# Turning the FFN's rounded weights by transposing DMA transfers, not by TensorE through PSUM

**Trace summary.** The page is one execution under the profiler, slowest core; times in us unless marked ns, Lnnn a source line. Parts: engine busy times, 40 slices in busy tenths (PEclk is TensorE's granted clock), DMA queues, the critical chain, the costliest instruction groups (busy, mean ns, idle before and its releaser), DMA issues.

```text
span 349.8 us, 5234 instructions
## 1 busy us (share of the span) xinstructions
PE 325.4 (93%) x1886; PEld 298.0 (85%) x1887; DVE 262.5 (75%) x481; ACT 175.6 (50%) x288; POOL 178.8 (51%) x177
## 2 busy tenths in 40 slices
PE   0699999999999999999999999999999999998980
PEld 0698998888999999999999989999998888887640
DVE  4999899775477676958998477687768853698785
ACT  2932653343334355554334488777989833304500
POOL 6499794767777677300286446446476640000012
PEclk9999999999999999999999999999999999999997
DMA  7776736373635464853334540433053300000004
GB/s 303 251 239 242 262 109 209 121 243 120 197 105 182 142 195 130 298 219 116 125 123 148 154 131 0 107 105 88 25 162 106 120 2 0 1 2 0 2 13 167
DMA packets 18648, 46.01 MB, mean 132 GB/s; under 512 B 4048, under 2 KB 9024, under 8 KB 18624
## 3 DMA queue, kind: packets, MB, share of 16 engines
q1 hardware_dynamic: 14464, 38.69, 33.8%
q10 hardware_dynamic: 1952, 4.59, 4.0%
q0 software_dynamic: 2208, 2.42, 2.4%
HBM read 38.58 MB, written 3.96 MB: 122 GB/s over the span
## 4 chain that ended last, share of the span: by engine, by line
PE 79%; DVE 11%; POOL 4%; ACT 3%; issue 1%; DMA 1%; DVEq 0%; ACTq 0%; POOLq 0%
PE psum L479 22%; PE psum L481 21%; PE psum L480 21%; PE psum L618 5%; PE psum L583 2%; POOL w_lo L381 2%; PE psum L584 2%; PE psum L758 2%; DVE ffn_out L1371 1%; DVE pT_lo L1223 1%; DVE rows L1258 1%; DVE extremes L1269 1%; DMA rows<-x_rows 1%; DVE rows L1380 1%; DVE stats L1261 1%
## 5 line engine op out<-in xcount | busy, mean ns | idle before, releaser
L425 POOL DMA_INDIRECT layer<-staged x48 | 55.8, 1163 | 22.0 <-issue 10.7
L795 ACT ACTIVATE w_hi<-raw 128x1024 fp32r<-128x1024 f32 x56 | 58.6, 1054 | 16.6 <-PE psum L481 15.7
L479 PE MATMUL psum<-xT_hi,w_hi 128*128 128x384 f32 x192 | 65.0, 339 | 2.0 <-DVE xT_lo L1041 1.2
L480 PE MATMUL psum<-xT_lo,w_hi 128*128 128x384 f32 x192 | 64.7, 337 | 0.0
L481 PE MATMUL psum<-xT_hi,w_lo 128*128 128x384 f32 x192 | 64.7, 337 | 0.0
L998 DVE TENSOR_TENSOR w_lo<-raw,w_hi 128x1024 fp32r<-128x1024 f32 x38 | 50.5, 1336 | 11.0 <-ACT w_hi L795 10.7
L381 POOL TENSOR_TENSOR w_lo<-raw,w_hi 128x1024 fp32r<-128x1024 f32 x18 | 46.3, 2580 | 9.2 <-ACT w_hi L795 6.1
L451 POOL TENSOR_SCALAR probs<-probs,row_inv 128x384 f32<-128x384 f32 x48 | 27.3, 588 | 38.8 <-DVE row_inv L1092 38.8
L843 ACT ACTIVATE yT_hi<-psum,bias 128x384 fp32r<-128x384 f32 x24 | 14.0, 583 | 59.6 <-PE psum L481 59.6
L479 PE MATMUL psum<-yT_hi,w_hi 128*128 128x384 f32 x128 | 43.3, 338 | 0.0
L480 PE MATMUL psum<-yT_lo,w_hi 128*128 128x384 f32 x128 | 43.1, 337 | 0.0
(11 more groups left out here) (176 smaller groups left out, 711.2 us busy)
## 6 DMA issues: line engine op xcount, KB each, us to landing
raw<-weights SPq DMA_DIRECT2D x56, 512.0 KB, 3.6
ffn_raw<-w_gate_up ACTq DMA_DIRECT2D x6, 512.0 KB, 4.5
layer<-picked SPq DMA_DIRECT2D x3, 576.0 KB, 7.2
rows<-x_rows SPq DMA_DIRECT2D x3, 512.0 KB, 4.2
k_hi<-k_hi SPq DMA_DIRECT2D x16, 96.0 KB, 3.1
k_lo<-k_lo SPq DMA_DIRECT2D x16, 96.0 KB, 3.2
ffn_raw<-w_down ACTq DMA_DIRECT2D x4, 352.0 KB, 5.3
out_rows<-rows SPq DMA_DIRECT2D x5, 256.0 KB, 2.1
```

The source lines that it names most:

```text
L425: pool.indirect_dma_start(layers[g], bass.IndirectOffsetOnAxis(ap=staged[b][:, 0, g:g + 1], axis=0), staged[b][:, 1, g:g + 1], None).then_ ...
L479: pe.matmul(out_ap, a_hi, b_hi, start=first, stop=False)
L480: pe.matmul(out_ap, a_hi, b_lo, start=False, stop=False)
L795: act.activation(w_hi[:, r, :], raw[r][:], ACT.Copy).then_inc(hi_split, 1)
```

**Old kernel.**

- time, median of 3 runs: 351.52 us (351.32 to 352.11)
- the profiled execution: its time, its span: 351.5 us, 349.8 us
- PE busy, share of the span: 325.4 us, 93%
- DVE busy: 262.5 us, 75%
- ACT busy: 175.6 us, 50%
- POOL busy: 178.8 us, 51%
- chain that ended last: PE 79%, DVE 11%, POOL 4%, ACT 3%
- HBM read, written: 38.58 MB, 3.96 MB: 122 GB/s over the span

**Task.**

```python
x = x + _L0_gnn_ref(_layernorm(x, axis=-1), edge_index, edge_type_5, ...)
x = x + _L0_ffn_ref(_layernorm(x, axis=-1)[None], clip_x, clip_down, w_gate, w_up, w_down)[0]

# in _L0_gnn_ref (all weights 1024 x 1024)
q = x @ wq.T + bq;  k = x @ wk.T + bk;  v = x @ wv.T + bv
q2 = q @ wiq.T + biq;  k2 = k @ wik.T + bik;  v2 = v @ wiv.T + biv    # each split into 16 heads of 64
scores = q2 @ k2.T * scale + mask[None]
out = softmax(scores) @ v2                                            # heads joined again
return out @ wo.T + bo

# in _L0_ffn_ref: w_gate and w_up are 352 x 1024, w_down is 1024 x 352
def _weight_fake_quant(w):
    scale = jnp.max(jnp.abs(w), axis=1, keepdims=True) / QMAX
    return jnp.clip(_ste_round(w / scale), -QMAX - 1.0, QMAX) * scale
gate = jnp.einsum('bsh,ih->bsi', xq, _weight_fake_quant(w_gate))
up = jnp.einsum('bsh,ih->bsi', xq, _weight_fake_quant(w_up))
h = _act_fake_quant(silu(gate) * up, clip_down[0])
return jnp.einsum('bsi,hi->bsh', h, _weight_fake_quant(w_down))
```

**Modification.** The five turns on TensorE (L549 to L570) and the copies out of PSUM on ScalarE (`take_ffn`, L846) and VectorE (L1125) are gone. ScalarE's queue issues transposing transfers in their place, from `ffn_int` into `gate_upT` or `downT`: two for each gate and up job, of 128x1024 bf16 each, and four for each down job, of 128x384 each, 14 in all. The next job's load is issued behind them. For the down jobs the rounded rows lie 384 apart in `ffn_int`, not 352. The next rounding's last step waits for the earlier transposes to land. TensorE waits for all of them ahead of the FFN, and ScalarE and VectorE ahead of K2's results.

```diff
@@ -251,6 +251,10 @@
             c, m = n // NT, n % NT
             return slice(0, P), slice(4 * c, 4 * c + 4), slice(m * P, (m + 1) * P)
 
+        def turns_to(j):
+
+            return sum(2 if kind == "gate_up" else 4 for kind, _ in FFN_JOBS[:j + 1])
+
         def unit(p, i):
 
             return p * KT + i
...
@@ -534,9 +538,7 @@
                 u, r = unit(K2, c), c % RING
                 if half == 0:
                     pe.wait_ge(lo_split, u + 1)
-                    if c == 0:
-                        pe.wait_ge(ffn_ready, 10)
-                    elif c > 1:
+                    if c > 1:
                         pe.wait_ge(k2_ready, 2 * c if c > 2 else 2)
                 for k in range(half * KT // 2, (half + 1) * KT // 2):
                     if c == 0:
...
@@ -546,28 +548,6 @@
                                k == 0, k == KT - 1)
                 if half:
                     mm.then_inc(unit_done, 1)
-
-            def turn_ffn(j):
-
-                kind, t = FFN_JOBS[j]
-                pe.wait_ge(ffn_rounded, j + 1)
-                if j:
-                    pe.wait_ge(ffn_ready, 2 * j)
-                if kind == "gate_up":
-                    for g, b in enumerate((4, 7)):
-                        into = bank[b].bitcast(BF16)
-                        for k in range(KT):
-                            mm = pe.transpose(into[:, k * P:(k + 1) * P],
-                                              ffn_int[:, g * F + k * P:g * F + (k + 1) * P], ident_b[:])
-                else:
-                    for it in range(IT):
-                        into = bank[4 if it < 2 else 7].bitcast(BF16)
-                        w = min(P, I - it * P)
-                        for q in range(4):
-                            c = (4 * (it % 2) + q) * P
-                            mm = pe.transpose(into[0:w, c:c + P], ffn_int[:, q * I + it * P:q * I + it * P + w],
-                                              ident_b[:])
-                mm.then_inc(ffn_turned, 1)
 
             def scores(h):
                 e, c = h % 2, h // 2
...
@@ -592,20 +572,10 @@
                       start=True, stop=True).then_inc(dead_ready, 1)
             for i in range(KT):
                 v2_unit(i // RING, i % RING)
-                if i == 3:
-                    turn_ffn(0)
             for i in range(KT):
                 project_unit(Q, i)
-                if i == 0:
-                    turn_ffn(1)
-                if i == 4:
-                    turn_ffn(2)
             for i in range(KT):
                 project_unit(Q2, i)
-                if i == 0:
-                    turn_ffn(3)
-                if i == 4:
-                    turn_ffn(4)
             for i in range(KT):
                 project_unit(K, i)
 
...
@@ -733,6 +703,7 @@
                 pe.matmul(bank[TOP_BANKS[n]][:, n:n + 1], ones[0:1, :], top[0:1, 2 + n:3 + n], start=True, stop=True) \
                     .then_inc(top_all, 1)
 
+            pe.wait_ge(ffn_turned, 16 * turns_to(len(FFN_JOBS) - 1))
             for n in TURN_ORDER:
                 c, m = n // NT, n % NT
                 if n == 2:
...
@@ -843,18 +814,19 @@
                     ins = act.activation(yT_hi[:, i, :], bank[r][:, 0:N], ACT.Identity, bias=bias[:, BIAS[p], i:i + 1])
                 ins.then_inc(y_hi_ready, 1)
 
-            def take_ffn(j):
+            def turn_ffn(j):
 
                 kind, t = FFN_JOBS[j]
-                act.wait_ge(ffn_turned, j + 1)
-                into = bank[4].bitcast(BF16)
+                act.wait_ge(ffn_rounded, j + 1)
                 if kind == "gate_up":
-                    ins = act.activation(gate_upT[:, :, 0, t * P:(t + 1) * P], into.rearrange("p (k i) -> p k i", k=KT),
-                                         ACT.Copy)
+                    for g in range(2):
+                        act.dma_start_transpose(gate_upT[:, :, g, t * P:(t + 1) * P], ffn_int[:, g * F:(g + 1) * F]) \
+                            .then_inc(ffn_turned, 16)
                 else:
-                    ins = act.activation(downT[:, 0:2, 4 * t * P:4 * (t + 1) * P],
-                                         into.rearrange("p (t f) -> p t f", t=2), ACT.Copy)
-                ins.then_inc(ffn_ready, 1)
+                    for q in range(4):
+                        f = (4 * t + q) * P
+                        act.dma_start_transpose(downT[:, :, f:f + P], ffn_int[:, q * IT * P:(q + 1) * IT * P]) \
+                            .then_inc(ffn_turned, 16)
                 if j + 1 < len(FFN_JOBS):
                     load_ffn(j + 1)
 
...
@@ -1119,20 +1092,11 @@
                 steps[0] += tiles
                 dve.wait_ge(dve_step, steps[0])
                 if j:
-                    dve.wait_ge(ffn_turned, j)
-                dve.tensor_scalar(ffn_int[:, s], ffn_raw[:, s], -ROUND, None, ALU.add).then_inc(ffn_rounded, 1)
-
-            def take_ffn(j):
-
-                kind, t = FFN_JOBS[j]
-                dve.wait_ge(ffn_turned, j + 1)
-                into = bank[7].bitcast(BF16)
-                if kind == "gate_up":
-                    ins = dve.tensor_copy(gate_upT[:, :, 1, t * P:(t + 1) * P], into.rearrange("p (k i) -> p k i", k=KT))
-                else:
-                    w = I - 2 * P
-                    ins = dve.tensor_copy(downT[0:w, 2, 4 * t * P:4 * (t + 1) * P], into[0:w, 0:4 * P])
-                ins.then_inc(ffn_ready, 1)
+                    dve.wait_ge(ffn_turned, 16 * turns_to(j - 1))
+                into = ffn_int[:] if kind == "gate_up" else \
+                    ffn_int[:, 0:tiles * IT * P].rearrange("p (t i) -> p t i", t=tiles)[:, :, 0:I]
+                source = ffn_raw[:] if kind == "gate_up" else ffn_raw[:, s].rearrange("p (t i) -> p t i", t=tiles)
+                dve.tensor_scalar(into, source, -ROUND, None, ALU.add).then_inc(ffn_rounded, 1)
 
             def k2_tail(c):
                 for e, of in enumerate(HALVES):
...
@@ -1170,29 +1134,19 @@
                             .then_inc(v2_ready, 1)
                 if i == 1:
                     round_ffn(0)
-                if i == 3:
-                    take_ffn(0)
                 if i == 5:
                     round_ffn(1)
             for i in range(KT):
                 project_unit(Q, i)
-                if i == 0:
-                    take_ffn(1)
                 if i == 2:
                     round_ffn(2)
-                if i == 4:
-                    take_ffn(2)
                 if i == 6:
                     round_ffn(3)
             dve.wait_ge(residual_ready, NT)
             for i in range(KT):
                 project_unit(Q2, i)
-                if i == 0:
-                    take_ffn(3)
                 if i == 2:
                     round_ffn(4)
-                if i == 4:
-                    take_ffn(4)
 
             for i in range(KT):
                 project_unit(K, i)
...
@@ -1210,6 +1164,7 @@
                 if i in (2, 3, 4, 5):
                     pick(i - 2)
 
+            dve.wait_ge(ffn_turned, 16 * turns_to(len(FFN_JOBS) - 1))
             k2_tail(0)
             k2_tail(1)
             dve.wait_ge(mask_ready, 1)
...
```

More of the change, by code:

```diff
@@ L189, in gnn_ffn @@
         ffn_turned = sem("ffn_turned")
-        ffn_ready = sem("ffn_ready")
         v2_done = sem("v2_done")
@@ L900, in _ @@
                 if i == 3:
-                    take_ffn(0)
+                    turn_ffn(0)
             for i in range(KT):
@@ L904, in _ @@
                 if i == 0:
-                    take_ffn(1)
+                    turn_ffn(1)
                 if i == 4:
-                    take_ffn(2)
+                    turn_ffn(2)
             act.wait_ge(residual_ready, NT)
@@ L912, in _ @@
                 if i == 0:
-                    take_ffn(3)
+                    turn_ffn(3)
                 if i == 4:
-                    take_ffn(4)
+                    turn_ffn(4)
             for i in range(KT):
@@ L921, in _ @@
             act.activation(top[:, 16:18], clip[:, 0, :], ACT.Exp, scale=-1.0)
+            act.wait_ge(ffn_turned, 16 * turns_to(len(FFN_JOBS) - 1))
             k2_head(0)
```

**Estimate beforehand.** TensorE was taken to bound the kernel from V2 to Q2, the five turns standing in its chain of waits: 351.5 - 4.1 + 0.2 = 347.6 us, with a range of 346.8 to 361 us.

**Effect.** Run time went up by 0.75%.

The kernel became slower. Over 15 executions each, the median is 355.94 us (352.96 to 362.96) with the change and 352.11 us (351.3 to 353.44) before. The ratio is 1.0075, with a 95% interval of 1.0054 to 1.0096. Medians here are of all executions and ratios of the undisturbed ones alone, so the two need not agree to the last tenth.

The account below looks back on a forecast made before the run.

Parts of the forecast that it names:

- the 0.2 us left for small stalls: Allowance added to the forecast time for small stalls where the change acts: 0.2 us.
- what the turns were worth: TensorE's chain from V2 to Q2: removing five FFN weight turns takes 3 x 0.91 + 2 x 0.69 = 4.1 us off.
- the list of what the transposes could delay: ScalarE's queue: 14 transfers must not delay the next job's weight load (about 5 us remain) or the rounding (about 0.6 us).
- had room there: ScalarE and VectorE lose their PSUM evictions, but both had room, so that is worth nothing by itself.
- slow to issue: ScalarE's queue, within the slower case: slow issue was one possible reason for 9 us a pair, landing the load 4 us late.
- 2 to 4 us for a pair: Transposes on ScalarE's queue: a pair moves 0.5 MB, judged against a 1 MB load landing in 4.5 us; it fits.
- the way to slower: Transposes at 9 us a pair delay load, rounding and low part; TensorE waits 3 us in four jobs: 359 us; chance 0.36.
- one for one: VectorE's rounding before the low part: starting more than about 0.6 us late, it stalls TensorE by the same amount.

**Why the prediction was wrong.**

The forecast was 347.6 us, faster than before by the 4.1 us that the turns held on TensorE. The measured median was 355.94 us against 352.11 us before, ratio 1.0075. That lies within the stated 346.8 to 361 us, but on the other side of the kernel before. The step that failed is the 0.2 us left for small stalls, which rests on ScalarE issuing the transposes without delay to its own next work. Issuing them held ScalarE, and TensorE's waits and a lower clock came to 7.5 us in the profiled execution.

**The main cause: issuing the transposes holds ScalarE.** Nothing that stands behind a transpose in ScalarE's program started before it was issued. In the changed kernel one takes 1.2 to 2.4 us to issue, a job 2.7 to 6.7 us, and ScalarE paused up to 6.8 us ahead of the next high part of the weights. The low part on VectorE and TensorE's unit wait behind it. With the same transposes issued by SyncE at most some 2.5 us after the same moments the kernel took 351.09 us; with ScalarE made to wait for SyncE's issue it took 356.74 us. The hold is worth 5.7 us there, of the 355.94 - 348.76 = 7.2 us that the transposes cost on ScalarE's queue against a kernel without any. That is more than the net loss of 3.8 us. The pauses in that kernel were somewhat longer than in the changed one (up to 8.4 us), so 5.7 us is rather too high for the hold there.

**Right: what the turns were worth.** The prediction read from the chain of waits that five turns cost 3 x 0.91 + 2 x 0.69 = 4.1 us. With the transposes left out altogether the kernel ran at 348.76 us, a ratio of 0.9888, that is 3.4 to 3.9 us faster than before (2.8 us between the profiled spans, where the pace of a unit on TensorE differed as well). Issued by SyncE where its loads leave room, all 14 transposes gave 348.94 us.

**Wrong: the list of what the transposes could delay.** The prediction named two things, the FFN load behind them in the queue, and the rounding with the low part behind it. It left out the third, ScalarE's own next instruction. Of the evictions that fall away it said that ScalarE and VectorE "had room there", and it even thought of a queue "slow to issue", but let that delay the load alone. The room was real as an average, 50% busy, but a unit on TensorE lasts 4.2 us in that stretch (24 matmuls 0.176 us apart), and after a pause of 6.8 us in one piece the low part came 0.9 us too late for TensorE. The trace of before had a row that could mislead: there a pair of plain loads was issued in 0.94 us next to an ACTIVATE of 1.02 us on the same engine, which looks as if issues were free. But that ACTIVATE stands ahead of the loads in ScalarE's program; the high part behind them started only at 70.07 us, after their issue had ended at 69.97 us.

**Not sized by the bytes: the issue of the transposes.** The prediction took 2 to 4 us for a pair from the bytes. The issue of the three gate and up pairs took 2.81, 2.66 and 3.72 us, within that; no row shows when a transpose landed, so the 2 to 4 us to landing stay untested. The four transposes of a down job, for which no term of their own was set, took 6.7 us to issue in both jobs. They hold fewer bytes in all (384 KB against 512 KB), so the bytes were the wrong measure.

**Half right: the way to slower.** The prediction's rival, with a chance of 0.36, was that slow transposes (9 us a pair) make the next FFN load land late in four of five jobs and VectorE's rounding and the low part slip, ending at 359 us, 7.5 us slower; measured were 3.8 us. A late load did appear, but in one job: the first down load landed 9.4 us after its issue, VectorE waited 3.8 us for it and TensorE 3.5 us at the start of Q2, near the one for one that the prediction gave. In another place that rule failed: ahead of Q, VectorE waited 3.0 us for a load in the kernel without transposes and 4.8 us with SyncE issuing at ScalarE's time, and TensorE lost nothing and 0.4 us from 66 to 170 us. With each load issued ahead of the transposes the kernel still took 355.62 us, ratio 1.0073. So the late load isn't needed for the loss. In the profiled execution of the changed kernel it stands right ahead of the longest wait, though, and without it TensorE waited 3.4 us in the stretch and not 5.7. How much of the loss goes by way of it stays open. That the range held the measured time owes something to luck: its upper end came from pairs of 9 us in four jobs, which no run showed.

**Not foreseen: the clock.** TensorE's 3.5 us wait was followed by a restart at a granted clock of 0.50, 1.2 GHz, and the mean over the next 20 us was 0.91, worth 1.8 us. Waits of TensorE in the stretch (5.7 us) and this (1.8 us), less the 4.1 us gained, come to 3.4 us; the two spans differ by 4.4 us. Most of the last us is pace: at full granted clock some ten more units of 24 matmuls took 4.24 us and not 4.16 (an estimate of 0.8 us), and why is open. In the kernel where SyncE issued and ScalarE was held, the waits were shorter one by one (2.1 us at most), the clock stayed at 1.00 in the stretch, and the loss was there all the same. So the clock is no necessary part of it.

The page "DMA: Bandwidth & Descriptors" of the Trainium skill, section "Issuing engines are not separate DMA queues", says that starting DMAs from several engines only saves the sequencer's time to initiate them, "which is usually small relative to the DMA itself". The first half agrees with these runs: on SyncE the issues were no shorter than on ScalarE at the same time (4.9 to 5.4 us a gate and up pair against 2.7 to 3.7 us), and what was gained is that ScalarE no longer waited for them. The second half can't be checked for transposes, whose landing no row shows. But their issue, 1.2 to 2.4 us for one, wasn't small for this kernel, where the hold was worth up to 5.7 us.

**What to carry to other kernels.**

Before a transfer is moved onto the queue of an engine that also computes, ask how long its issue keeps that engine from its next instruction, and set that against the longest pause that the pipeline allows there, not against the engine's busy share. Here transposing transfers gave the full gain from SyncE, which computes nothing (348.94 us), and a loss from ScalarE's (355.94 us). To tell a hold from crowding, issue from another engine at the same moment, and then put the hold back by a semaphore, and compare the pauses in the two traces.

**What the runs showed of the hardware.**

- Issuing one transposing transfer took 1.2 us at least, for 128x1024 and 128x384 alike, with medians of 1.35 us for 128x1024 and 1.48 us for 128x384 in the changed kernel. A transfer of 128x2048 took 2.88 us.
- The time of an issue isn't fixed. Of two 128x1536 transfers in one execution, the one issued at 128.8 us took 1.57 us and the one at 146.3 us took 7.75 us, and pairs of 128x1024 took 4.9 to 5.4 us from SyncE when they started beside an FFN load, and when they didn't 2.6 to 2.8 us in five cases of six (4.8 us in the sixth). What stretches it is open: no run varied the other transfers in flight alone.
- The transposes move their data in packets of about 244 bytes on average (2.36 MB in 9664 packets), and yet a stretch with a DMA share of 0.70, against 0.53 before, cost TensorE only 0.4 us.
- At a granted clock of 1.00, and with no wait between them, units of 24 matmuls of 128x384 ended every 4.16 us in one stretch and every 4.24 us in another, 173 and 177 ns a matmul. One execution kept 4.16 us from 131 to 194 us, another 4.24 us from 90 to 187 us. Such a difference of pace over 15 units is 1.2 us, a third of the gain looked for here.
